# A graph network's transformer node stage: the norm behind the feed-forward moved to VectorE, with Newton steps for its inverse root

**Profiler page.** How to read it: one execution, slowest core, us unless ns; L and a number is a source line. 1 busy time by engine, 2 the same in 40 slices (tenths; PEclk the granted TensorE clock), 3 DMA queues, 4 the chain that set the end, 5 groups by cost and what they waited for, 6 DMA issues and landing times. The chain is left out here.

```text
span 7599.6 us, 37104 instructions
## 1 busy us (share of the span) xinstructions
PE 1283.1 (17%) x8049; PEld 1112.1 (15%) x8049; DVE 4666.3 (61%) x9328; ACT 1410.9 (19%) x3648; POOL 4386.9 (58%) x4445
## 2 busy tenths in 40 slices
PE   7100000143443333333000000370000001000000
PEld 6100000033343333332000000250000001000000
DVE  7677777687676667996677777544443434433435
ACT  0122212220000002442000000262222211222223
POOL 1666566545565554005666666426777767777775
PEclk9555555555555555556555555585555555555555
DMA  9555445323333224773555555203333332333332
GB/s 347 179 181 185 164 161 171 120 85 103 101 109 103 95 98 157 296 268 91 176 179 174 180 179 181 85 20 93 106 99 101 101 90 66 111 102 101 97 100 80
DMA packets 338944, 1032.97 MB, mean 136 GB/s; under 512 B 100325, under 2 KB 163137, under 8 KB 331294
## 3 DMA queue, kind: packets, MB, share of 16 engines
q0 software_dynamic: 166752, 401.68, 18.9%
q1 hardware_dynamic: 116642, 342.34, 12.9%
q10 hardware_dynamic: 55324, 286.57, 10.1%
HBM read 602.97 MB, written 427.39 MB: 136 GB/s over the span
## 5 line engine op out<-in xcount | busy, mean ns | idle before, releaser
L708 POOL DMA_INDIRECT rows<-table,idx x3136 | 3091.7, 986 | 1446.0 <-issue 1022.3
L635 POOL DMA_INDIRECT by_src<-ebuf,place x784 | 767.8, 979 | 561.4 <-DVE place L1277 295.9
L1280 DVE SCALAR_TENSOR_TENSOR psA<-psA,cont,dstf 128x128 f32<-128x128 f32 (+1 forms) x2349 | 838.0, 357 | 291.2 <-remote 205.9
L1269 DVE TENSOR_TENSOR sc<-rows,ebuf 128x56 f32<-128x56 f32 x112 | 28.2, 252 | 1196.5 <-DMA rows<-table,idx 1196.5
L1280 DVE SCALAR_TENSOR_TENSOR sums<-sums,cont,psA 128x128 f32<-128x128 f32 (+1 forms) x1512 | 521.2, 345 | 225.0 <-remote 139.9
L934 PE MATMUL psA<-dstf,ones 128*128 128x512 f32 x10 | 9.9, 1113 | 3446.9 <-DVE dstf L2169 3446.9
L803 PE MATMUL psA<-attr,sums 128*128 128x49 f32 x1568 | 406.0, 403 | 747.4 <-DVE attr L1458 735.3
L803 PEld LDWEIGHTS psA<-attr,sums 128*128 128x128 f32 x1568 | 397.0, 326 | 761.1 <-DVE attr L1458 748.7
L934 PEld LDWEIGHTS psA<-dstf,ones 128*128 128x128 f32 x10 | 2.7, 318 | 3448.6 <-issue 3448.6
L2050 DVE TENSOR_TENSOR_SCAN psA<-rows,psA 128x1980 f32<-128x1980 f32 x112 | 480.0, 4286 | 3.9
L1211 ACT ACTIVATE psA<-df 128x60 f32<-128x60 f32 (+1 forms) x168 | 40.4, 241 | 2104.9 <-DVE df L1269 1120.4
(11 more groups left out here) (332 smaller groups left out, 5548.4 us busy)
## 6 DMA issues: line engine op xcount, KB each, us to landing
dstf<-spread_wide SPq DMA_DIRECT2D x168, 924.0 KB
states<-sums ACTq DMA_DIRECT2D x150, 952.0 KB, 3.7
rows<-by_src SPq DMA_DIRECT2D x55, 1035.0 KB, 5.1
states<-sums ACTq DMA_DIRECT2D x56, 1008.0 KB
spread_wide<-sums SPq DMA_DIRECT2D x56, 924.0 KB, 24.3
states<-sums ACTq DMA_DIRECT2D x56, 903.0 KB
rows<-table,idx POOLq DMA_INDIRECT x3136
msg<-low_rows SPq DMA_DIRECT2D x56, 448.0 KB
```

The costliest lines, as they stand in the source:

```text
L635: pool.indirect_dma_start(by_src[:, :], bass.IndirectOffsetOnAxis(ap=place[:, s, j:j + 1], axis=0), payload[:, s, j, :], None).then_inc(so ...
L708: pool.indirect_dma_start(rows[:, at:at + GW[ph]], None, table[ph][:, :], bass.IndirectOffsetOnAxis(ap=idx[:, s, j:j + 1], axis=0)).then_i ...
L1269: return dve.tensor_tensor(o_, a_, b_, op)
L1280: return dve.scalar_tensor_tensor(o_, a_, s_, b_, op0, op1)
```

**Old kernel.**

| what | value |
|---|---|
| time, median of 3 runs (lowest, highest) | 6677.1 us (6671.12, 6688.41) |
| span of the profiled execution | 7599.6 us |
| VectorE busy over the span | 4666.3 us, 61% |
| GpSimd busy | 4386.9 us, 58% |
| ScalarE busy | 1410.9 us, 19% |
| TensorE busy (weight loads) | 1283.1 us, 17% (1112.1 us) |
| of 4880 to 5120 us: TensorE, VectorE, ScalarE busy | 166.3, 105.7, 143.3 us |

**Task.**

```python
def _layer_norm(x, g, b, eps=1e-05):
    m = jnp.mean(x, axis=-1, keepdims=True)
    v = jnp.mean((x - m) ** 2, axis=-1, keepdims=True)
    return (x - m) / jnp.sqrt(v + eps) * g + b
...
out = agg.reshape(n, H) @ Wo + bo
x = _layer_norm(x + out, ln1_g, ln1_b)
h = jax.nn.gelu(x @ W1 + b1, approximate=False) @ W2 + b2
return _layer_norm(x + h, ln2_g, ln2_b)          # the norm of the change
...
x = _layernorm(x + _L2_gnn_ref(...), axis=-1)     # one more norm, behind it
```

**Patch.** The norm behind the feed-forward no longer uses ScalarE. VectorE adds the epsilon to the variance, makes a first guess of the inverse root from the bits of the number, takes three Newton steps, and applies scale and shift to the seven blocks itself. On ScalarE `outer_first` is gone; the counts that other waits use follow. `link` makes VectorE wait for the end of the instruction.

```diff
                 def inner(k):
                     root(1, KB, 0)
-                    centre(2 * KG + (3 * k - 2 if k > 1 else k), x1s[k % 2], x1_ready)
-
-                def outer_first(k):
-
-                    root(1, KB, 0)
-                    centre(2 * KG + 3 * k + 2 - int(k == KG - 1), yq, y_scaled)
+                    centre(2 * KG + max(2 * k - 1, 0), x1s[k % 2], x1_ready)
...
                         for i in range(8):
-                            if k and i == 4:
-                                outer_first(k - 1)
                             ff.add()
...
-                    outer_first(KG - 1)
                     outer_second(KG - 1)
...
                     tell(tt(yq, yq, mmX, ALU.add), fr)
-                    spread_of(yq)
+                    for b in range(KB):
+                        m = dve.bn_stats(halves[:, b, :], yq[:, b, :])
+                    link(m)
+                    for b in range(KB):
+                        m = dve.bn_aggr(spreadv[:, b, :], halves[:, b, :])
+                    link(m)
+                    v, y, q, m0 = (small[:, 8, 14 + KB * k:14 + KB * (k + 1)] for k in range(4))
+                    link(ts(v, spreadv[:, :, 1], 1e-5, ALU.add))
+                    link(ts(y.bitcast(I32), v.bitcast(I32), 1, ALU.arith_shift_right))
+                    link(ts(y.bitcast(I32), y.bitcast(I32), -1.0, ALU.mult, float(0x5f3759df), ALU.add))
+                    for _ in range(3):
+                        link(tt(q, y, y, ALU.mult))
+                        link(stt(q, q, -0.5, v, ALU.mult, ALU.mult))
+                        link(stt(y, q, 1.5, y, ALU.add, ALU.mult))
+                    link(stt(m0, spreadv[:, :, 0], -1.0, y, ALU.mult, ALU.mult))
+                    for b in range(KB):
+                        m = ts(yq[:, b, :], yq[:, b, :], y[:, b:b + 1], ALU.mult, m0[:, b:b + 1], ALU.add)
+                    link(m)

                 def outer_second(g):

-                    dve.wait_ge(y_scaled, g + 1)
                     link(tt(yq, yq, bcol("L2_gnn_ln2_g"), ALU.mult))
```

More of the change, by code:

```diff
@@ L394, in build @@
         x1_ready = sem("x1_ready")
-        y_scaled = sem("y_scaled")
         y_ready = sem("y_ready")
@@ L1073, in inner @@
                     root(1, KB, 0)
-                    centre(2 * KG + (3 * k - 2 if k > 1 else k), x1s[k % 2], x1_ready)
-                def outer_first(k):
-                    root(1, KB, 0)
-                    centre(2 * KG + 3 * k + 2 - int(k == KG - 1), yq, y_scaled)
+                    centre(2 * KG + max(2 * k - 1, 0), x1s[k % 2], x1_ready)
                 def outer_second(k):
                     root(1, KB, 0)
-                    centre(2 * KG + 3 * k + 3 - int(k == KG - 1), yq, y_ready)
+                    centre(2 * KG + 2 * k + 2 - int(k == KG - 1), yq, y_ready)
                 def evict(g):
@@ L1098, in normed @@
                 def normed(g):
-                    act.wait_ge(n_norm, KG * 5 + g + 1)
+                    act.wait_ge(n_norm, KG * 4 + g + 1)
                     for b in range(KB):
@@ L2009, in _ @@
                 sr = Steps(scores_ready, NG * ph)
-                holds = Steps(hold_step, (B - 1) * NG * ph)
+                holds = Steps(hold_step, (B - 1) * NG * min(ph, 2))
                 accs = Steps(acc_step, (B - 1) * NG * ph)
```

**Forecast.** The node stage was taken as a loop of latencies with no engine full. 36 us won less 4 for the last group made 32, taken as 29 for unexplained TensorE gaps: 6648 us, range 6628 to 6674.

**Effect.** Change in run time: -0.58%.

The kernel with the change takes 6639.09 us (median of 4 runs, 6635.26 to 6640.80) where the kernel before takes 6677.18 us: ratio 0.9942, 95% interval 0.9930 to 0.9953. That is 38 us less.

A forecast was written before the change was run, and what follows sets the result against it.

The forecast's parts named there:

- ScalarE's detour of 6.2 us: Node stage, between Gelu 4 and 5 in six of seven steps: table loads, root and norm; the change removes 6.2 us.
- Six steps at 6 us, 36 us in all: Node stage: removing ScalarE's stretch moves the rest of each of six steps up by 6 us, 36 us together.
- 6.2 less 0.5: ScalarE between the Gelus: the 6.2 us stretch goes, some 0.5 us of waiting takes its place.
- Matmuls that stay at the faster pace give back 1 to 1.6 us: TensorE behind its 5.81 us wait: the next four records took 3.36 us; keeping pace gives back 1 to 1.6 us.
- It lies beside the Gelus, so it is free: VectorE in six steps: its added work replaces a 5.99 us wait beside the Gelus and costs nothing.
- About 4.4 us more of VectorE's work for each group: VectorE's norm: 13 small instructions at about 0.22 us and seven applications at about 0.2 us, about 4.4 us.
- the old wait of 5.99 us: VectorE in six steps before the change: a 5.99 us wait that the added work was to replace.
- The last group, 3.7 us more: Last group: VectorE's wait was only 0.37 us and the application hidden behind the tables, so some 3.7 us are added.
- A few us held back for TensorE's unexplained gaps: TensorE gaps without a releaser in two steps may take back a few us; 32 us of gain taken as 29.
- The way to the slower side: VectorE paces every group like the last: seven times 3.7 us, about 26 us slower, 6703 us; chance of slower 0.05.

**Why the prediction came out right, and what it missed.**

The forecast was 6648 us, 29 us less, in a range of 6628 to 6674; 38 us less were measured, and 32.6 of them show in the node stage, between the trace after and a second trace of the kernel before that was taken with the experiments (their runs are 35.1 us apart). The main cause of the measured gain is the one that was named: ScalarE's detour of 6.2 us between Gelu 4 and Gelu 5 is gone, and with it the fall of TensorE's clock behind it. Each is about half of it in the traces: keeping TensorE busy in the gap took 16.9 us off the stage, and dropping the detour, less what VectorE's new work cost, 15.7 more. At TensorE's full clock, with the detour kept and the engine fed dummy matmuls in the gap, a step took 30.82 us; with the detour gone, the one step that kept the full clock, one in which VectorE had no tables to write yet, took 24.97 us. That is 5.85 us for the detour of 6.2.

The account of the mean step, over the second to the sixth of the seven, is: 33.94 us before; 3.12 less by the clock (30.82 with the dummy matmuls); 5.85 less by the detour (24.97); 2.67 given back, which makes the 27.64 measured. Five such steps make 31.5 us.

- **Six steps at 6 us, 36 us in all: the sum came out near, by errors that cancel, which is luck.** The detour's part, about 6 us, was right. By its own terms the step's gain would have been 6.7 to 7.3 us (6.2 less 0.5, and 1 to 1.6 on top); it was put at 6 without a reason. The five steps measured gained 6.3 each: more by the clock, less by VectorE's work, as the next two points say.
- **"Matmuls that stay at the faster pace give back 1 to 1.6 us": mis-sized.** This counted the two matmuls right behind the gap (3.36 us for four records in place of 1.77). Keeping TensorE busy in the gap alone, with ScalarE's detour left as it was, made the kernel 29.7 us faster (ratio 0.9954, interval 0.9941 to 0.9968), and a step 3.1 us shorter than in the second trace. In one of the five steps before the change the half pace did end with those two matmuls, and that step was 1.56 us longer than one at the full clock. In two it held through the next transposes as well (2.4 us), and in the other two the clock fell once more at the matmuls for the tables or began low from that fall (4.0 and 5.2 us).
- **"It lies beside the Gelus, so it is free": this step failed.** About 4.4 us more of VectorE's work for each group was right in size (its terms, 13 at 0.22 and seven at 0.2, make 4.3; measured were 2.63 us for the small instructions and 1.89 for the applications, 4.5). It was held against the old wait of 5.99 us, but that wait went with the detour it waited for. In the shortened step VectorE's chain (norm, tables, second norm) is later than ScalarE and TensorE: ScalarE waits 1.86 us for the second norm's statistics, and TensorE 0.58 us for the tables. Five more Newton steps, 3.0 us a group, made the stage 17.8 us longer, in part through TensorE's clock, which the longer waits brought down; free in six groups, it would have been 3.
- **The give-back has two parts.** In two of the five steps ScalarE's late norms let TensorE wait 2.2 us ahead of the matmuls for the tables, and the clock fell before these matmuls were done, as the rows in the last section show for one of them; the step behind each began at the half clock. With TensorE kept busy in its waits the mean step went from 27.64 to 26.50 us: 1.1 us for the clock. The other 1.5 us, up to 24.97, remain at the full clock and belong to VectorE's chain.
- **The last group, 3.7 us more: right.** Its tables' first write comes 4.58 us after its statistics, against 0.69 us in the second trace of the kernel before (4387.44 to 4388.13), 3.9 us more. The stretch from this group's Gelus to the end of the stage, which also lost the sixth detour, came out 2.1 us shorter (53.16 us against 55.28), as 6 less and 3.9 more would have it.
- **A few us held back for TensorE's unexplained gaps: not needed.** Of the two traces of the kernel before only the first has them, whose span was 922 us above its time. In the second the steps take 32.4 to 36.1 us, not 41.

The way to the slower side, VectorE pacing every group as it does the last, did set in, but in part, and far too small (2.67 us) to undo the 9 us that a step had won.

Nor are the parts of the old detour worth their own lengths. The table switch alone, put back as a root of a constant (2.8 us in six steps), cost nothing: the stage took 248.7 us against 249.6. The application alone, put back on ScalarE, cost 3.9 us. Two things hide the price. One is the clock: with the switch put back it stayed at its higher level in all five steps, while the kernel after loses 1.1 us a step to it; why it stayed is not known, and with the application put back it fell in four of five. The other is the slack that VectorE's longer chain leaves: where there are tables to write, the step at the full clock took 26.87 us with no detour and 27.43 with 2.81 us of it, 0.6 more; in the one step without tables the same detour cost 2.5 (24.97 to 27.43). From there to the old detour of 6.19 us, 3.38 more, the step grew by 3.39 to 30.82. The Trainium skill, on its page "ScalarE: Activation LUTs", section "What ACT_TABLE_LOAD costs", gives 1.28 us for the load and 1.38 more for a drain. The trace with the switch put back agrees on the load (1.28 us) but shows no such drain: two loads and the root between them fill 2.81 us from Gelu 4 to Gelu 5, and they alone are 2.76.

What stays open is the clock's share: by the times the dummy matmuls in the kernel before are worth 30 us, by the two traces 17. The traced run of the kernel before took 6670.35 us, and the median of that kernel beside the run with the dummy matmuls was 6687.70; no trace shows where its longer runs lose those 17 us. The rest is firmer: timed beside each other, the kernel before with TensorE kept busy took 6658.02 us and the kernel after with the switch put back, both at the full clock in all five steps, 6641.81: 16.2 us apart, and their stages 16.6.

**What to carry to other kernels.**

A wait in a row tells what an engine waits for today, not how much room there is: before work is put into it, ask whether the change takes away what it waited for, and add up the new owner's whole chain in the shortened step. In a loop of latencies a gap on one engine is also paid at the clock of TensorE, so price it with the granted clock of the whole step, not only with the matmuls right behind the gap. And when one part put back alone costs nothing, look for what else became longer, and at the granted clock, before you call that part free.

**What the runs showed of the hardware.**

TensorE's clock fell behind short waits, and the length of the wait did not settle whether it did. In the kernel after it waited 2.24 us ahead of the matmuls for the tables, and within them the clock fell, as its timeline shows:

```profile
4232.56 0.49 PE L839 MATMUL psA<-WA,rows 128*128 128x128 f32 x2 [2.24 <-ACT rows L1044]
...
4233.48 0.59 PE L839 MATMUL psA<-WA,rows 128*128 128x128 f32 x2
...
4235.00 0.78 PE L839 MATMUL psA<-WA,rows 128*128 128x128 f32 x2
```

The same pair of records went from 0.49 to 0.78 us. With the table switch put back it waited 2.43 us in each step, at another place, and the granted clock was 1.00 in all of them:

```profile
4227.52 1.77 PE L852 MATMUL psA<-rows,W 128*128 128x448 f32 x4 [2.43 <-ACT dstf L1140]
```

At that same place a shorter wait, with the application put back on ScalarE, was followed by a fall within the next four records:

```profile
4196.86 2.33 PE L854 MATMUL psA<-rows,W 128*128 128x448 f32 x4 [2.19 <-ACT dstf L1149]
```

So a kernel with more work on ScalarE's path was as fast as one with less; what decides between the cases was not found. The Trainium skill describes, on its page "TensorE: Matmul & The Clock Gate", section "HAM oscillation — how this bites in real kernels", a loop in which TensorE waits for DMA longer than it works: the wait brings it back to the lower clock, and the next piece of work starts cold. The second trace of the kernel before shows the same behind a wait for ScalarE, though that wait is far shorter than the work of the step (23 to 27 us of TensorE's time): after each 5.81 us the next four records take 3.34 to 3.36 us, where they take 1.77 at the full clock.
